# A two-layer state-space and expert kernel: how layer 0's combine weights are transposed and broadcast

## The chip, the cores and the metric

The kernel runs on the 8 cores of one Trainium2 chip. Each core takes one of 8 batch entries (1024 tokens of 128 features) with all the weights, and nothing passes between cores. The metric is the device time of the slowest core, in microseconds (us).

## The reference

Two layers, each a mixer and then a mixture of experts, with a modulated layer norm ahead of each and a gated residual behind it:

```python
h = layernorm(x) * (1 + ca) + sa
x = x + ga * L0_mamba(h)      # 256 inner channels, 16 states, scan over 1024 steps
h = layernorm(x) * (1 + cb) + sb
x = x + gb * L0_moe(h)        # the part that is changed
# layer 1: the same shape, with a 128-channel scan and 8 linear experts, top 2

def L0_moe(xf):               # 8 experts, top 2, plus a shared expert
    probs = softmax(xf @ router_w)
    topw, topi = top_k(probs, 2)
    combine = zeros(n, 8).at[arange(n), topi].add(topw)
    h = silu(einsum('nd,edf->nef', xf, w1))
    routed = einsum('ne,ned->nd', combine, einsum('nef,efd->ned', h, w2))
    shared = silu(gate) * up @ shared_down
    return routed + sigmoid(xf @ shared_gate_w) * shared
```

## The kernel before

Everything is fp32 but for the piece that is changed. The 1024 tokens go through layer 0 in four chunks of 256 (`E0`) and through layer 1 in five of 128, 256, 256, 256 and 128 (`E1`). The work is cut into some 1,400 small tasks: `scan0(p, i)` is one VectorE scan of 256 steps, `product(p)` the product that feeds it, `h1`, `cb` and `second0` are the experts' first matmul, the spread of the combine weights over 128 partitions, and the second matmul. Each engine executes its tasks strictly in its order, and semaphores tie the engines together. The orders are written out in the table `PLANNED` (one list of positions per engine and task name). A second table, `BANKS`, gives the PSUM bank of each use of `mm`, which has four banks; `claim` waits until a bank's last user has let go of it.

Layer 0's expert stage for a chunk runs like this. `logits` on TensorE; 18 small VectorE steps, `route`, which leave nine weights per token in `comb0` (8 experts and the shared gate); then `split`, four more VectorE steps that write the weights as a sum of three bf16 numbers into `comb_parts`; `combT0` on TensorE, which turns them to 96 rows by 256 tokens with a bf16 identity; a ScalarE copy to `combT`; `cb` on TensorE, nine bf16 matmuls per chunk that pick a row with `pick_row` and spread it over 128 partitions; and `hw0`/`hws` on VectorE, which multiply the experts' activations `h_act` by the spread weights. Layer 1's combine weights (`combT1_`) are already transposed in fp32 by TensorE with `ident`.

Layer 0's mixer per chunk: `xs0`, `zs0`, `xdbl0`, `dtpre0`, `dt0`, then `dt` and `dtx` go to memory and come back replicated over partitions (`dt_load0`, `dtx_load0`; `c0` does it for the rows of C), then 16 `product` and 32 `scan0` on VectorE, 16 `hc` on GpSimd, `sums0` on TensorE, `ygate0`, `out0`, `residual0`. Layer 1 is alike: `u1` on GpSimd, `scan1` on VectorE, `sums1`, `cy`, `out1`, `gate1`, `residual1`, then `route(1, c, j)`, `combT1`, `bias1`, `expert1` on TensorE (512 columns of four experts each), and `mix1` on VectorE (one instruction per expert and 128 tokens).

The weights' transfers are issued by `load` on SyncE in the order first, x, conv0, mix0, rows, low, moe0, blk1, x_rest, mods.

Of the kernel before, what the change touches and what calls it, by code (L numbers as in the profile page):

```python
# [92 lines left out]
def tasks():  # L93
# [57 lines left out]
    for f in range(2):  # L151
        for c in range(N1 if f else N0):
# [31 lines left out]
        "fold_blk1": (18,),
        "var_eps": (2, 8, 12, 13, 41, 63, 92, 114, 58, 82, 104, 129, 139, 142, 146, 166, 169),
        "rstd": (3, 9, 14, 16, 42, 64, 94, 115, 59, 83, 105, 130, 140, 144, 148, 167, 170),
        "shift": (4, 11, 15, 17, 43, 65, 95, 116, 60, 84, 106, 131, 143, 145, 149, 168, 171),
# [31 lines left out]
        "silu_h": (95, 106, 112, 118, 120, 160, 162, 168, 171, 173, 217, 218, 225, 230, 231, 259, 260,  # L219
            271, 273, 280),  # L220
        "xz1": (140, 197, 237, 302, 303),
        "abs1": (156, 203, 241, 306, 325),
        "softexp1": (157, 207, 242, 308, 326),
        "softln1": (158, 208, 243, 309, 327),
        "xdbl1": (144, 204, 247, 307, 315),
        "cmat": (143, 200, 264, 314, 322),
# [14 lines left out]
        "stats": (0, 4, 6, 9, 72, 154, 247, 323, 146, 222, 304, 380, 400, 403, 447, 515, 547),
        "aggr": (1, 5, 8, 10, 73, 155, 248, 324, 147, 224, 305, 381, 401, 405, 449, 516, 548),
        "dt0": (7, 37, 64, 149),
        "ygate0": (68, 150, 239, 319),
        "residual0": (71, 153, 246, 322),
        "shared": (132, 216, 299, 375),
        "hws": (135, 217, 301, 376),
        "residual_moe0": (145, 221, 303, 378),
        "product": (13, 14, 17, 20, 23, 26, 29, 32, 35, 39, 42, 45, 48, 51, 54, 57, 60, 63, 67, 74, 77,
# [1505 lines left out]
```

## Time and profile before

| | |
|---|---|
| median of 3 runs | 339.22 us (338.87 to 339.26) |
| the profiled execution, its own time | 339.48 us |
| its span, slowest core | 337.7 us (cores: 334.2 to 337.7) |
| mean granted TensorE clock of that core | 0.741 of full speed |
| VectorE busy | 261.1 us, 77% |
| TensorE busy | 244.1 us, 72% |
| ScalarE, GpSimd busy | 212.1 us, 171.5 us |

The span runs from the first to the last instruction of the slowest core; 1.8 us of the execution's own time lie outside it. Busy shares are means over stages with different limits, so they say which engine to look at and not what a change is worth. The granted clock has two levels here, 1.0 (2.4 GHz) and 0.5 (1.2 GHz).

### The profile page before, as it was taken

The page shows a single profiled execution, that of the slowest core. Times are in us where ns is not written, and L with a number is a line of the kernel's source. Part 1 is how long each engine was busy: PE and PEld are TensorE (multiplying, and loading weights), DVE is VectorE, ACT ScalarE, POOL GpSimd, SP SyncE. Part 2 cuts the span into 40 slices and gives each one's busy share as a digit, 9 for nine tenths or more (in the row PEclk, how much of TensorE's full clock was granted, in tenths as well). Part 3 has the DMA queues.
Part 4 walks back from the last instruction along what each step waited for, and adds up shares of the span by engine and source line. Part 5 has one row for each costly group of instructions (what it writes and reads, how often), then busy time and mean ns, then how long its engine had stood idle before and what let it go on. Part 6 is the DMA issues. An engine that isn't in the chain of part 4 may idle for free. (4 is left out here: it accounts for less than half of the span.)

```text
span 337.7 us, 4451 instructions; the slowest of 8 cores (334.2 to 337.7 us)
## 1 busy us (share of the span) xinstructions
PE 244.1 (72%) x1198; PEld 153.4 (45%) x1198; DVE 261.1 (77%) x648; ACT 212.1 (63%) x445; POOL 171.5 (51%) x231
## 2 busy tenths in 40 slices
PE   5699989964686688876394795867649797094793
PEld 5467656532444555554252473545426352032431
DVE  1012288998899978899989889758889777999677
ACT  1514599894679757689786781877988534262110
POOL 7523676766345566357647235663777233374100
PEclk9585896965599755599878767678969657658559
DMA  5951911556600027340003200024000442000000
GB/s 133 244 176 64 270 41 67 140 177 174 199 5 2 0 93 181 102 112 2 0 0 113 110 1 0 0 54 167 1 2 2 103 166 70 16 1 1 2 16 23
DMA packets 12747, 25.56 MB, mean 76 GB/s; under 512 B 1673, under 2 KB 7473, under 8 KB 12594
## 3 DMA queue, kind: packets, MB, share of 16 engines
q1 hardware_dynamic: 12722, 25.28, 25.9%
q8 instruction: 10, 0.16, 0.2%
q14 instruction: 15, 0.12, 0.1%
HBM read 21.41 MB, written 3.87 MB: 75 GB/s over the span
## 5 line engine op out<-in xcount | busy, mean ns | idle before, releaser
L852 POOL TENSOR_TENSOR sums<-h,c_rep 128x512 f32<-128x512 f32 x64 | 81.1, 1269 | 57.9 <-DVE h L1193 55.3
L1193 DVE TENSOR_TENSOR_SCAN h<-da,carry,u 128x256 f32<-128x256 f32 x96 | 66.7, 732 | 0.2
L984 ACT ACTIVATE da<-dt_rep,pack_mix 128x256 f32<-128x256 f32 x128 | 56.2, 498 | 10.6 <-DVE h L1193 7.3
L1178 DVE TENSOR_TENSOR u<-dtx_rep,b_rep 128x512 f32<-128x512 f32 x64 | 44.0, 691 | 8.4 <-DMA dtx_rep<-dtx 6.1
L873 POOL TENSOR_TENSOR u<-dtx_rep,dt_rep 128x512 f32<-128x512 f32 x16 | 20.5, 1295 | 21.8 <-DVE sums L1209 21.8
L891 ACT ACT_TABLE_LOAD x24 | 30.8, 1283 | 0.4
L913 ACT ACTIVATE xn<-x,shift,rstd 128x128 f32<-128x128 f32 x32 | 14.1, 485 | 26.3 <-POOL shift L826 26.3
L1527 PE MATMUL mm<-sums,state_sum 128*32 128x256 f32 x256 | 23.7, 503 | 7.9 <-POOL sums L852 7.9
L1581 PE MATMUL mm<-hB,pack_moe 128*128 128x256 f32 x80 | 26.8, 473 | 2.2 <-ACT h_act L1032 1.4
L873 POOL TENSOR_TENSOR u<-rep 128x256 f32<-128x256 f32 (+1 forms) x24 | 21.8, 923 | 6.8 <-DVE sums L1209 6.5
L1447 PE MATMUL mm<-ident,xn 128*128 128x128 f32 x32 | 10.2, 414 | 20.8 <-ACT xn L913 18.9
L1605 PE MATMUL mm<-pack_moe,hw 128*128 128x128 f32 x144 | 22.6, 312 | 3.3 <-DVE hw L1254 2.5
L1677 PE MATMUL mm<-pack_blk,hB 128*128 128x512 f32 x32 | 25.0, 926 | 0.0
L1605 PEld LDWEIGHTS mm<-pack_moe,hw 128*128 128x128 f32 x144 | 20.1, 217 | 7.6 <-DVE hw L1254 5.0
L1310 DVE SCALAR_TENSOR_TENSOR x<-mm,comb,x 128x128 f32<-128x128 f32 x64 | 20.0, 346 | 3.3 <-PE mm L1677 2.2
L812 POOL TENSOR_SCALAR var_eps<-mean_var 128x2 f32<-128x2 f32 (+1 forms) x17 | 3.8, 224 | 33.0 <-DVE mean_var L1153 32.7
L1581 PEld LDWEIGHTS mm<-hB,pack_moe 128*128 128x128 f32 x80 | 17.1, 234 | 7.5 <-ACT h_act L1032 2.1
L1209 DVE TENSOR_TENSOR_SCAN sums<-u,carry 128x256 f32<-128x256 f32 (+1 forms) x32 | 19.6, 664 | 1.1 <-ACT u L1002 1.1
L1209 DVE TENSOR_TENSOR_SCAN sums<-b_rep,carry,u 128x256 f32<-128x256 f32 (+1 forms) x32 | 19.7, 663 | 0.9 <-POOL u L873 0.9
L1193 DVE TENSOR_TENSOR_SCAN h<-da,u 128x256 f32<-128x256 f32 x32 | 20.2, 670 | 0.0
L1507 PE MATMUL b_rep<-xdbl,sel_b 33*128 33x256 f32 x32 | 13.3, 562 | 8.5 <-DVE u L1178 8.5
L1146 DVE BATCH_NORM_STATS2 stats<-x 128x6 f32<-128x128 f32 x32 | 7.8, 283 | 13.5 <-DMA x<-in_x 13.1
(181 smaller groups left out, 505.9 us busy)
## 6 DMA issues: line engine op xcount, KB each, us to landing
dt_rep<-dt SPq DMA_DIRECT2D x8, 512.0 KB, 7.1
dtx_rep<-dtx SPq DMA_DIRECT2D x8, 512.0 KB, 8.6
c_rep<-rows SPq DMA_DIRECT2D x4, 512.0 KB, 5.3
dt_rep<-d SPq DMA_DIRECT2D x4, 512.0 KB, 5.0
pack_moe<-in_moe SPq DMA_DIRECT2D x1, 1216.0 KB, 9.7
dt<-dt SPq DMA_DIRECT2D x8, 128.0 KB, 2.2
dtx<-dtx SPq DMA_DIRECT2D x8, 128.0 KB, 3.0
rep<-d SPq DMA_DIRECT2D x4, 256.0 KB, 3.5
```

Source lines behind the costliest of these rows:

```text
L852: pool.tensor_tensor(sums0[:, p % SP0, :, 0:n], h[:, p % HP, :, 0:n], v, ALU.mult).then_inc(s_hc, 1)
L873: pool.tensor_tensor(u1[:, q % UP, :, 0:n], b_rows, dtx_k.unsqueeze(1).to_broadcast([P, 2, n]), ALU.mult).then_inc(s_u1, 1)
L891: act.preload_act_table_set("natural_log_exp_and_others")
L984: ins = act.activation(da0[:, p % DP0, i, 0:n], dt_rep[:, c % 2, n * k:n * k + n], ACT.Exp, scale=a0[:, k, s:s + 1])
L1178: dve.tensor_tensor(u[:, p % UB, :, 0:n], dtx_rep[:, c % 2, n * k:n * k + n].unsqueeze(1).to_broadcast([P, 2, n]), b_rep[:, ip, :, 0:n], A ...
L1193: ins = dve.tensor_tensor_scan(h[:, p % HP, i, 0:n], da0[:, p % DP0, i, 0:n], u[:, p % UB, i, 0:n], carry0[:, ring, i:i + 1] if c else 0.0 ...
L1209: ins = dve.tensor_tensor_scan(sums1[:, q % SP1, i, 0:n], da1(q)[:, i, 0:n], u1[:, q % UP, i, 0:n], carry1[:, ring, i:i + 1] if c else 0.0 ...
L1310: ins = dve.scalar_tensor_tensor(out=x[:, i, :], in0=bank_of("expert1", c, hh, i - v.start)[:, D * e:D * e + D], scalar=comb1[:, i, ee:ee ...
L1527: ins = pe.matmul(v[R * k:R * k + R, CW * m:CW * m + n], state_sum[:], sums0[:, (KPH * b + k) % SP0, i, 0:n], start=False, stop=(ip == IP ...
L1581: ins = pe.matmul(v[:, CW * k:CW * k + n], w1[:, 2 * j + k, :], hB[:, A0[c]:A0[c] + n], start=True, stop=True)
L1605: ins = pe.matmul(acc[:, D * i:D * i + D], src[:, P * i:P * i + P], w2[:, e, :], start=(e == 0 and i == 0), stop=(e == NE), skip_group_che ...
L1677: pe.matmul(v, hB[:, o:o + P], w_e1[:, 4 * hh:4 * hh + 4, :].rearrange("p e d -> p (e d)"), start=True, stop=True).then_inc(s_exp1, 1)
```

## The change

1. `split` goes (16 VectorE instructions), with its three-part buffers, `ident_bf`, `pick_row` and their set-up on GpSimd. `combT0` transposes `comb0` itself in fp32 with `ident` (9 rows in place of 96), ScalarE copies 9 fp32 rows, and `cb` spreads a row with a column of `ident` in fp32, K = 9 in place of 96. VectorE's list is 572 tasks long in place of 588.
2. All five orders and the banks are new. Where it bears on the prediction:
   - SyncE's loads: first, rows, x, conv0, low, mix0, moe0, blk1, x_rest, mods. `c0` of chunk 0 comes ahead of the stores of `dt`, right behind `rows0`.
   - GpSimd, start: `diag_d` (which waits for mix0) stands ahead of the first `shift`; `dtx0` of chunk 0 behind all four chunks' `shift`.
   - ScalarE, start: `neg_a` (waits for mix0) and `low_rank` ahead of the first `norm`; `zs0` and `xs0` of chunk 1 ahead of the first `exp0`.
   - TensorE, start: `low_rank` ahead of `xnT`. VectorE, start: `mods_b` ahead of `dt0` of chunk 0.
   - Seam of the layers: the first `scan1` already follows `scan0` number 54; between `residual0` of chunk 3 and its `route` stand seven more scans of layer 1 and the tasks `cy` and `gate1` of layer 1's chunk 0. Its `mix1` is laid between scans 13 and 16.
   - End: VectorE's last scan is followed by `route` of layer-1 chunks 2, 3 and 4 and then all `mix1` of these three (40 instructions). Before, `route` of chunk 2 stood among the scans.
3. `KEEP_WARM` is filled: behind the wait of a `claim`, and ahead of the task's own work, TensorE runs so many matmuls of `ident` by `ident` (128 by 128, fp32, two instructions each, as in `warm_up`). There are 157 of them at 34 of 158 claims; the largest: 12 ahead of the first `xnT`, 16 ahead of layer 0's second norm's transpose of chunk 0, 14 ahead of chunk 2's, 8 ahead of layer 1's first `xnT`, 7, 6 and 6 ahead of `combT0` of chunks 1, 2 and 3, 11 ahead of `combT1` of chunk 1, 18 ahead of layer 1's `sums1` number 6.

```diff
-PARTS = 3
-NSPLIT = 4
-    each("dve", "split", N0, NSPLIT)
...
-        "load": (1, 0, 2, 4, 3, 8, 9, 5, 6, 7),
+        "load": (2, 0, 3, 1, 5, 8, 9, 4, 6, 7),
...
-KEEP_WARM = ()
+KEEP_WARM = (0, 0, 12, 2, 0, 2, 1, 0, 0, 3, 1, 0, 0, 0, 0, 0, 0, 0, 0, 0, 0, 0, 0, 2, 16, 0, 0, 0, 0, 0, 0, 0,
...
-        combT = sb("combT", [PARTS * R, CW], BF16)
-        ident_bf = sb("ident_bf", [P, P], BF16)
-        pick_row = sb("pick_row", [PARTS * R, R], BF16)
+        combT = sb("combT", [NE + 1, CW])
...
             def combT0(c):
                 v = claim("combT0", c)
-                pe.wait_ge(s_split, NSPLIT * (c + 1))
+                pe.wait_ge(s_route[0], NR0 * (c + 1))
                 for i in range(E0[c] // P):
-                    parts = comb_parts[:, A0[c] // P + i].rearrange("p m e -> p (m e)")
-                    ins = pe.matmul(v[0:PARTS * R, P * i:P * i + P], parts, ident_bf[:], start=True, stop=True)
+                    ins = pe.transpose(v[0:NE + 1, P * i:P * i + P], comb0[:, A0[c] // P + i, :], ident[:])
                 ins.then_inc(s_combT0pe, 1)
...
                 for e in (2 * j, 2 * j + 1) if j < 4 else (NE,):
-                    ins = pe.matmul(v[:, CW * (e % 2):CW * (e % 2) + n], pick_row[:, e:e + 1].to_broadcast([PARTS * R, P]),
+                    ins = pe.matmul(v[:, CW * (e % 2):CW * (e % 2) + n], ident[0:NE + 1, e:e + 1].to_broadcast([NE + 1, P]),
                                     combT[:, 0:n], start=True, stop=True)
```

## Rows read from the trace of the kernel before

**Rows 1.** Busy time of each engine in the span, from the page.

```profile
PE 244.1 (72%) x1198; PEld 153.4 (45%) x1198; DVE 261.1 (77%) x648; ACT 212.1 (63%) x445; POOL 171.5 (51%) x231
```

**Rows 2.** Waits of VectorE after 46 us: waiter, releaser, us, times, longest.

```profile
DVE mx L1342 <- PE mm L1562: 4.2, 4, 2.9
DVE lgs L1338 <- PE mm L1562: 4.1, 4, 1.4
...
DVE hw L1254 <- PE mm L1591: 1.5, 1, 1.5
...
DVE x L1225 <- PE mm L1605: 0.3, 1, 0.3
```

**Rows 3.** Stretches: us, busy us and count per engine, PEclk, DMA share, GB/s.

```profile
214.00:262.00 48.00, 34.81 (x237) 23.44 (x236) 37.60 (x98) 41.32 (x92) 30.18 (x35) 0.83 0.13 40
262.00:311.00 49.00, 30.93 (x142) 15.55 (x144) 41.16 (x133) 20.61 (x61) 21.36 (x31) 0.67 0.20 61
...
sum 291.70, PE 205.53 PEld 124.41 DVE 251.56 ACT 191.47 POOL 146.48; mean PE 29.36 PEld 17.77 DVE 35.94 ACT 27.35 POOL 20.93
```

**Rows 4.** VectorE in order of time around chunk 0's split: start, us, instruction.

```profile
92.56 0.18 DVE L1242 CAST comb_parts<-comb 128x18 bf16<-128x18 f32 x1
...
93.41 1.38 DVE L1193 TENSOR_TENSOR_SCAN h<-da,carry,u 128x256 f32<-128x256 f32 x2
```

**Rows 5.** TensorE, chunk 0: transpose, experts and spreads, with their idle before.

```profile
86.38 0.66 PE L1447 MATMUL mm<-ident,xn 128*128 128x128 f32 x2 [3.99 <-ACT xn L913]
...
88.63 2.05 PE L1581 MATMUL mm<-hB,pack_moe 128*128 128x256 f32 x4
...
98.71 0.39 PE L1591 MATMUL mm<-combT,pick_row 96*128 96x256 bf16 x2
98.94 1.03 PE L1581 MATMUL mm<-hB,pack_moe 128*128 128x256 f32 x4
```

**Rows 6.** VectorE waits of the layers' seam and of layer 1.

```profile
226.58 0.18 DVE L1342 TENSOR_REDUCE mx<-mm 128x2 f32<-128x16 f32 x1 [2.89 <-PE mm L1562]
...
277.17 0.42 DVE L1225 TENSOR_TENSOR x<-x,mm 128x256 f32<-128x256 f32 x1 [1.42 <-PE mm L1669]
...
282.37 1.90 DVE L1310 SCALAR_TENSOR_TENSOR x<-mm,comb,x 128x128 f32<-128x128 f32 x6 [1.69 <-PE mm L1677]
...
324.12 0.17 DVE L1338 TENSOR_TENSOR lgs<-mm,gate_b 128x8 f32<-128x8 f32 x1 [1.20 <-PE mm L1562]
```

**Rows 7.** All engines over the start, SyncE's transfers (SPq) among them.

```profile
2.58 0.43 SPq L611 DMA_DIRECT2D pack_mix<-in_mix  x1
...
5.19 0.41 SPq L621 DMA_DIRECT2D pack_moe<-in_moe  x1
...
9.81 0.20 POOL L826 TENSOR_TENSOR shift<-neg_mean,rstd 128x2 f32<-128x2 f32 x1
9.96 2.78 POOL L768 TENSOR_TENSOR w_conv<-sums 128x256 f32<-128x256 f32 x4
...
14.31 2.61 PE L1460 MATMUL mm<-hA,w_conv 128*128 128x256 f32 x8
...
29.34 0.69 DVE L1160 SCALAR_TENSOR_TENSOR dt<-mm,dt 128x512 f32<-128x512 f32 x1 [5.58 <-ACT dt L971]
...
29.71 2.72 PE L1418 MATMUL mm<-silu_c,sums 128*128 128x1 f32 x12
...
43.12 1.29 DVE L1178 TENSOR_TENSOR u<-dtx_rep,b_rep 128x512 f32<-128x512 f32 x2 [6.14 <-DMA dtx_rep<-dtx]
```

**Rows 8.** Transfers: KB each, median us from issue to landing.

```profile
c_rep<-rows SPq DMA_DIRECT2D x4, 512.0 KB, 5.3
...
pack_mix<-in_mix SPq DMA_DIRECT2D x1, 319.0 KB, 9.2
```

**Rows 9.** TensorE's experts of layer 1 late in the kernel.

```profile
303.94 1.13 PE L1677 MATMUL mm<-pack_blk,hB 128*128 128x512 f32 x2
...
320.59 2.08 PE L1677 MATMUL mm<-pack_blk,hB 128*128 128x512 f32 x2
```

More of the change, by code:

```diff
@@ L162 @@
     "sp": {
-        "load": (1, 0, 2, 4, 3, 8, 9, 5, 6, 7),
+        "load": (2, 0, 3, 1, 5, 8, 9, 4, 6, 7),
         "rows0": (10, 20, 30, 40),
[3 rows of a table removed]
[3 rows of a table added]
         "dt_load0": (16, 17, 26, 27, 36, 37, 46, 47),
[5 rows of a table removed]
-        "store": (69, 71, 72, 73, 74),
[5 rows of a table added]
+        "store": (62, 71, 72, 73, 74),
     },
@@ L178 @@
         "constants_rest": (1,),
-        "w_conv0": (5,),
-        "diag_d": (6,),
-        "fold_out0": (19,),
+        "w_conv0": (6,),
+        "diag_d": (4,),
+        "fold_out0": (18,),
         "fold_moe0": (20,),
         "w_conv1": (7,),
[L184 to L187, printed above, removed]
[8 rows of a table removed]
+        "fold_blk1": (19,),
+        "var_eps": (2, 8, 11, 14, 42, 62, 91, 116, 59, 82, 105, 131, 124, 141, 160, 166, 169),
+        "rstd": (3, 9, 12, 15, 43, 64, 92, 117, 60, 83, 106, 132, 125, 142, 161, 167, 170),
+        "shift": (5, 10, 13, 16, 44, 65, 93, 118, 61, 84, 107, 133, 126, 143, 162, 168, 171),
[8 rows of a table added]
     },
@@ L198 @@
         "silu_c": (0,),
-        "neg_a": (3,),
-        "low_rank": (6,),
-        "norm": (1, 11, 12, 15, 87, 142, 210, 251, 136, 188, 232, 290, 316, 318, 329, 369, 373),
[17 rows of a table removed]
[L219 to L226, printed above, removed]
[8 rows of a table removed]
+        "neg_a": (2,),
+        "low_rank": (1,),
+        "norm": (3, 11, 12, 15, 89, 143, 207, 259, 138, 186, 232, 291, 271, 316, 365, 367, 370),
[17 rows of a table added]
+        "silu_h": (103, 104, 117, 120, 123, 157, 158, 167, 174, 176, 214, 215, 222, 224, 226, 266, 267,
+            277, 279, 280),
+        "xz1": (142, 195, 236, 300, 301),
+        "abs1": (146, 198, 253, 306, 323),
+        "softexp1": (148, 205, 256, 307, 324),
+        "softln1": (149, 206, 257, 308, 325),
+        "xdbl1": (144, 204, 255, 303, 305),
+        "cmat": (145, 197, 260, 304, 338),
[8 rows of a table added]
     },
@@ L237 @@
         "mods_a": (2,),
-        "mods_b": (11,),
+        "mods_b": (10,),
         "neg_a": (3,),
         "gates": (12,),
[L241 to L249, printed above, removed]
[11 rows of a table removed]
-        "split": (99, 100, 101, 102, 185, 186, 187, 188, 275, 276, 277, 278, 350, 351, 352, 353),
[13 rows of a table removed]
-        "route": (81, 82, 83, 84, 85, 86, 87, 88, 89, 90, 91, 92, 93, 94, 95, 96, 97, 98, 167, 168, 169,
[8 rows of a table removed]
+        "stats": (0, 4, 6, 8, 76, 149, 236, 316, 145, 214, 291, 382, 347, 408, 470, 481, 503),
+        "aggr": (1, 5, 7, 9, 77, 150, 237, 317, 146, 215, 292, 383, 348, 409, 471, 482, 504),
+        "dt0": (11, 29, 61, 151),
+        "ygate0": (71, 143, 229, 308),
+        "residual0": (75, 148, 235, 315),
+        "shared": (135, 209, 287, 375),
+        "hws": (138, 210, 288, 378),
+        "residual_moe0": (144, 213, 290, 380),
+        "product": (13, 14, 17, 20, 23, 26, 30, 33, 36, 39, 42, 45, 48, 51, 54, 57, 60, 64, 67, 70, 74,
[24 rows of a table added]
+        "route": (86, 87, 88, 89, 90, 94, 95, 96, 97, 98, 99, 100, 101, 102, 103, 104, 105, 106, 167,
[8 rows of a table added]
     },
@@ L289 @@
         "gate_rows": (12,),
-        "low_rank": (6,),
-        "xnT": (2, 13, 14, 21, 36, 68, 99, 127, 63, 91, 119, 148, 160, 163, 176, 188, 195),
-        "xs0": (4, 5, 15, 16, 18, 19, 24, 27),
-        "zs0": (3, 17, 22, 28),
-        "xdbl0": (7, 20, 30, 42),
+        "low_rank": (2,),
+        "xnT": (3, 13, 14, 21, 36, 68, 98, 128, 63, 91, 119, 154, 135, 166, 180, 183, 187),
+        "xs0": (5, 6, 16, 17, 18, 20, 25, 26),
+        "zs0": (4, 15, 22, 24),
+        "xdbl0": (7, 19, 30, 42),
@@ L306 @@
-        "xz1": (64, 92, 120, 150, 151),
-        "dtpre1": (67, 94, 122, 153, 154),
-        "xdbl1": (66, 96, 125, 155, 158),
-        "cmat": (65, 95, 124, 157, 159),
-        "out1": (146, 152, 166, 185, 190),
-        "combT1": (165, 169, 178, 192, 200),
-        "bias1": (167, 170, 180, 193, 201),
-        "sums1": (126, 134, 145, 149, 156, 162, 179, 183, 186, 187),
-        "expert1": (168, 171, 172, 173, 174, 175, 181, 182, 184, 191, 194, 197, 198, 199, 202, 203),
-        "logits": (37, 69, 100, 128, 161, 164, 177, 189, 196),
+        "combT0": (43, 73, 103, 133),
@@ new lines @@
+        "spread_b": (9, 10, 28, 33, 41, 56, 74, 90),
+        "sums0": (27, 29, 32, 34, 37, 44, 50, 60, 69, 81, 88, 93, 99, 112, 118, 121),
+        "h1": (39, 40, 46, 49, 53, 71, 72, 77, 83, 85, 101, 102, 108, 110, 114, 131, 132, 138, 139,
+            142),
+        "cb": (45, 48, 52, 55, 58, 75, 76, 80, 84, 87, 104, 105, 109, 113, 116, 134, 136, 141, 144,
+            146),
+        "second0": (47, 51, 54, 57, 61, 78, 79, 82, 86, 89, 106, 107, 111, 115, 117, 140, 143, 145, 147,
+            149),
@@ new lines @@
+        "xz1": (64, 92, 120, 155, 156),
+        "dtpre1": (67, 95, 125, 159, 160),
+        "xdbl1": (65, 96, 126, 158, 162),
+        "cmat": (66, 94, 122, 161, 164),
+        "out1": (129, 163, 175, 178, 184),
+        "combT1": (148, 168, 186, 191, 195),
+        "bias1": (150, 169, 189, 193, 196),
+        "sums1": (124, 127, 153, 157, 165, 172, 176, 177, 179, 182),
+        "expert1": (151, 152, 170, 171, 173, 174, 190, 192, 194, 197, 198, 199, 200, 201, 202, 203),
+        "logits": (38, 70, 100, 130, 137, 167, 181, 185, 188),
@@ L505, in adaln_blocks @@
         s_lg, s_route, s_ex = ([sem(f"s_{n}{f}") for f in range(2)] for n in ("lg", "route", "ex"))
-        s_split, s_combT0pe, s_combT0, s_cb, s_h1, s_h1a, s_hw0, s_sh, s_hws, s_sec0, s_x1 = (
-            sem(f"s_{n}") for n in ("split", "combT0pe", "combT0", "cb", "h1", "h1a", "hw0", "sh", "hws", "sec0", "x1"))
+        s_combT0pe, s_combT0, s_cb, s_h1, s_h1a, s_hw0, s_sh, s_hws, s_sec0, s_x1 = (
+            sem(f"s_{n}") for n in ("combT0pe", "combT0", "cb", "h1", "h1a", "hw0", "sh", "hws", "sec0", "x1"))
         s_xz1pe, s_xz1, s_xdbl1pe, s_xdbl1, s_dtpre1, s_abs1, s_softexp1, s_soft1, s_dt1, s_dtx1, s_cmatpe, s_cmat = (
@@ L714, in adaln_blocks @@
         N_CONST0 = 6
-        N_CONST = N_CONST0 + 7 + NE + 3 + SLO + PARTS
+        N_CONST = N_CONST0 + 5 + NE + 2 + SLO
         @block.gpsimd
@@ L735, in constants_rest @@
                 pool.memset(carry1[:], 0.0).then_inc(s_const, 1)
-                pool.memset(comb_parts[:], 0.0).then_inc(s_const, 1)
-                pool.memset(pick_row[:], 0.0).then_inc(s_const, 1)
                 for e in range(NE):
                     pool.memset(rev[:, e:e + 1], float(NE - e)).then_inc(s_const, 1)
-                n = N_CONST0 + 7 + NE
+                n = N_CONST0 + 5 + NE
                 pool.wait_ge(s_const, n)
@@ L744, in constants_rest @@
                                    pattern=[[-1, SHI], [0, R], [-SHI, SLO]], channel_multiplier=1).then_inc(s_const, 1)
-                pool.tensor_copy(ident_bf[:], ident[:]).then_inc(s_const, 1)
                 pool.affine_select(out=order_x[:], in_=order_x[:], compare_op=ALU.not_equal, fill=1.0, base=0,
                                    pattern=[[-1, KPH], [-KPH, R]], channel_multiplier=1).then_inc(s_const, 1)
-                n += 3
+                n += 2
                 for a in range(SLO):
@@ L754, in constants_rest @@
                                        base=-a, pattern=[[-SLO, R]], channel_multiplier=1).then_inc(s_const, 1)
-                    n += 1
-                for k in range(PARTS):
-                    pool.wait_ge(s_const, n)
-                    pool.affine_select(out=pick_row[:], in_=pick_row[:], compare_op=ALU.not_equal, fill=1.0, base=-R * k,
-                                       pattern=[[-1, R]], channel_multiplier=1).then_inc(s_const, 1)
                     n += 1
@@ L1020, in combT0 @@
                 wait(act, s_cb, 5 * c)
-                act.copy(combT[:, 0:E0[c]], bank_of("combT0", c)[0:PARTS * R, 0:E0[c]]).then_inc(s_combT0, 1)
+                act.copy(combT[:, 0:E0[c]], bank_of("combT0", c)[0:NE + 1, 0:E0[c]]).then_inc(s_combT0, 1)
             def silu_h(c, j):
@@ L1230, in residual0 @@
                 add_to_x(span(1, c), bank_of("out0", c), s_x0)
-            def split(c, k):
-                v = span(1, c)
-                parts = [comb_parts[:, v, m, 0:NE + 1] for m in range(PARTS)]
-                if k == 0:
-                    dve.wait_ge(s_route[0], NR0 * (c + 1))
-                    if c == 0:
-                        dve.wait_ge(s_const, N_CONST)
-                else:
-                    dve.wait_ge(s_split, NSPLIT * c + k)
-                (lambda: dve.tensor_copy(parts[0], comb0[:, v, :]),
-                 lambda: dve.tensor_tensor(comb_rest[:, v, :], comb0[:, v, :], parts[0], ALU.subtract),
-                 lambda: dve.tensor_copy(parts[1], comb_rest[:, v, :]),
-                 lambda: dve.tensor_tensor(parts[2], comb_rest[:, v, :], parts[1], ALU.subtract),
-                 )[k]().then_inc(s_split, 1)
             def hw0(c, j):
@@ L1373, in _ @@
                              "scan0": scan0, "scan1": scan1, "ygate0": ygate0,
-                             "residual0": residual0, "split": split, "hw0": hw0, "shared": shared_, "hws": hws, "residual_moe0": residual_moe0,
+                             "residual0": residual0, "hw0": hw0, "shared": shared_, "hws": hws, "residual_moe0": residual_moe0,
                              "cy": cy, "gate1": gate1, "residual1": residual1,
```

15 lines of the change are left out of this document (2 added, 13 removed), and 150 rows, old and new, of tables (KEEP_WARM, PLANNED).

## The prediction

> **What bounds the kernel now.** I read the busy times first [rows 1]. VectorE is the fullest engine, with 261.1 us of 337.7; TensorE has 244.1. Then I read VectorE alone, since every stage feeds it. From 46 us to the end it is busy 251.6 us of 291.7 [rows 3], so 40.1 us are idle. The waits of that stretch are 13 rows, from 4.2 to 0.3 us each, 27.5 us together [rows 2]; the rest is a few hundredths of a microsecond between instructions and the last store. Nearly all of these waits are ended by TensorE, though TensorE has time to spare: the waits are the latency of a chain (norm, transpose, logits, route), not its load. Part of that latency is the clock. The same expert matmuls, four instructions, took 2.05 us at 88.6 us and 1.03 us at 98.9 [rows 5]. So three things can move the end: VectorE's work, its waits, and the time at which its long run of products and scans begins, 43.12 us [rows 7].
>
> The idle share is uneven. From 214 to 262 us, where layer 0 hands over to layer 1, VectorE is idle 10.4 us of 48.0; from 262 to 311 us, 7.8 of 49.0 [rows 3]. In the other 194.7 us it is idle 21.9, or 11%.
>
> **The change part by part.**
>
> Split removed. Four VectorE instructions per chunk take from 92.56 to 93.41 us in chunk 0, 0.85 us [rows 4]; in the three other chunks the next instruction follows a little sooner, some 0.78. Four chunks give 3.2 us. Nothing hides them, since VectorE is the bound there: -3.2. GpSimd's set-up of `pick_row` and `ident_bf` goes too, but its first `shift` will wait for a transfer (below), so that gives nothing.
>
> Spread in fp32. A `cb` of two experts was 0.39 us for two bf16 instructions; in fp32 it is four instructions of 256 columns, and the nearest row of that form is the experts' own, 1.03 us at the full clock and 2.05 at half [rows 5]. That is +0.64 or +1.66 us for each of 16 groups, and half for 4 single ones: TensorE gets 11.5 us more work at the full clock, 30 at half. The cover is the products and scans (2.0 us a pair) which the order puts between the `hw0`. Only one of the 20 `hw` waited for a spread before, 1.5 us [rows 2]. I let a third of the groups show at the cheap price: 6 by 0.64, so about +3 with what covers remain. Its bounds are 0 (all hidden) and 20 by 1.66, or 33, if all show at half clock. The transpose becomes two fp32 instructions, like the norm's, 0.66 us [rows 5]; the copy to `combT` keeps its 256 columns. That is at most 0.4 us a chunk more, behind VectorE's scans.
>
> The start. This is where an order costs something. mix0 was issued at 2.58 us and landed 9.2 us later, at 11.8 [rows 7, 8]. It now stands behind rows and low, one slot ahead of moe0, which was issued at 5.19; so it goes out at about 4.7. If landing takes as long again it lands at 13.9; if it is the transfers ahead that set it, still near 12. I take 13. GpSimd now makes `diag_d`, which needs mix0, ahead of the first `shift`, and ScalarE `neg_a` ahead of `norm`. With 0.6 for `diag_d`, `shift` moves from 9.81 to 13.6, and `w_conv`, 2.78 us long, ends at 16.6 instead of 12.7 [rows 7]. `xs0` started at 14.31 and now can at about 17.4: 3 us late. Some of TensorE's work from there to `dt0` ran at the low clock; with fillers in front I give back 1. VectorE's `mods_b` now stands ahead of `dt0`: TensorE ended it at 29.71 + 2.72 = 32.4, 3.1 us after `dt0` could go at 29.34 [rows 7]; if the spreads of B and `mods_b` run at the full clock, both are ready together. I take 1. That is +3. Against it, `c_rep`, 512 KB [rows 8], leaves the crowd of transfers ahead of the first product. Its own latency, 5.3 us, bounds the gain; as the crowd is five transfers of one size that share the engines, I take a third of it, 1.8. Net +1.2, between -2 and +5. What is late next is the first product, and with it all that VectorE has to do.
>
> The Trainium skill ("DMA: Bandwidth & Descriptors", Two DMAs through the same engine are not ordered) says that within one queue of one DMA engine transfers start in the order of issue. By that, only low's bytes are added ahead of mix0 and it lands near 12, which would make the sum 1 us smaller. The trace has mix0 in one place only, so it does not decide.
>
> The seam and layer 1. Two long waits stand here: 2.89 us for the logits at 226.6, and 1.42 and 1.69 us in the run of `mix1`, where VectorE had nothing but `mix1` and TensorE's experts set the pace [rows 6]. The new order puts seven more scans (two of 256 steps), `cy` and `gate1` between `residual0` and `route` of chunk 3, and lays `mix1` of layer 1's chunk 0 between scans. If these two stretches came down to the 11% of the others, their idle time would be 5.3 and 5.4 in place of 10.4 and 7.8: -7.5. I take -6, as an order that fills gaps on paper leaves some. Bounds: 0 and -12.
>
> The end. The last scan is now followed by 51 small route steps, and 40 `mix1`; TensorE has ten experts to compute behind it. A pair of their instructions took 1.13 us warm and 2.08 cold [rows 9]; VectorE needs about 1.27 for the four `mix1` that use them (1.90 for six [rows 6]). Warm, VectorE sets the pace and the 1.20 us wait for the last logits [rows 6] goes; cold, TensorE does, and ten times 0.8 us are lost. I take -1, between -3 and +8.
>
> Fillers. 157 times two instructions, 0.21 us each filler warm and 0.43 cold by the pitch of the experts' rows halved (half the columns), so 33 to 67 us of TensorE's time. They run behind a claim's wait and ahead of the data's wait. The largest lie in front of norms: TensorE sat idle 3.99 us ahead of chunk 0's second transpose [rows 5], and 16 fillers take 3.4 us warm, which fits, but 6.8 cold, which does not. I cost them at nothing, with that gap as cover.
>
> Sum: -3.2 + 3 + 1.2 - 6 - 1 = -6. The profiled execution took 339.48 us by its own time, 1.8 over its span and 0.3 over the median of the runs. So 339.48 - 6 = 333.5 us, for the median of the runs as well.
>
> **Rivals.**
>
> *Larger gain.* The fillers shorten most waits: the seam and layer 1 give 10, the spreads nothing, the end 2. 339.5 - 3.2 + 1.2 - 12 = 325.5. For it: nearly every wait is TensorE's latency [rows 2]. Against: 27.5 us is all that there is. Chance 0.15.
>
> *Waits only move.* The new order has as many waits as the old one, elsewhere: split and start alone remain, 337.5. Chance 0.14. With a start at its upper bound too, 339.5 - 3.2 + 5 - 2 = 339.3, no change: chance 0.06.
>
> *Slower: TensorE runs cold and becomes late.* The fillers overrun their gaps (16 cold ones by 2.8 us, and 14, 11 and 18 likewise where the gap is shorter), and the spreads cost 1.66 us a group. Half of the 20 groups showing is +16, less 3.2 for the split and 6 for the rest, and +1.2: 347.5. It decides from the point where TensorE adds more than 8 us to VectorE's waits. For it: the clock stands at 0.67 over 262 to 311 us, where TensorE had work for 31 of 49 us [rows 3], so short runs do not hold it. Against: the spreads are work themselves, and 0.83 was granted in the seam at 35 of 48 us. The Trainium skill ("TensorE: Matmul & The Clock Gate", HAM oscillation) says the clock falls in idle gaps between bursts and each next burst starts cold; the trace agrees, with 2.05 us against 1.03 for the same work [rows 5]. Fillers at 34 of 158 claims leave many gaps as they were. Chance 0.25.
>
> **How the numbers follow.** The forecast, 329 to 337 us around 333.5, has 0.40; the larger gain 0.15; moved waits 0.14; no change 0.06; slower 0.25. 0.2% (0.7 us) is about what a measurement of this kernel can tell from no change. Faster is 0.40 + 0.15 + 0.14 = 0.69, same 0.06, slower 0.25. For the range I leave out the lower half of the larger gain and the upper half of the slower case: 326 to 343.
>
> **What would show it.** VectorE's busy time 258 us. First product near 44.3 us, `shift` near 13.6. `cb` in 72 fp32 instructions, four of them in about 1.0 us; `hw` waiting 3 us more in total. The mean clock of the slowest core above 0.741. The wait of `mx` for the logits of chunk 3 below 1 us. VectorE's waits from 46 us on near 23 in place of 27.5. The forecast is wrong if the first product comes after 47 us, if four `cb` instructions mostly take 2 us, or if VectorE waits longer than 30 us.

## The result, and the profile after

The changed kernel takes 349.2 us (median of 4 runs, 346.1 to 350.0) against 339.05 of the kernel before: a ratio of 1.0279 [1.0244, 1.0314] (in brackets its 95% interval), which is 9.5 us of 339.5. I had forecast 333.5 and a range from 326 to 343. Some executions are slow, with one die's cores at a lower clock and ending later: the times here are medians of all executions, while the ratios, and the times that have a count of executions beside them, leave the slow ones out. In the profiled executions the slowest core went from 337.7 to 348.1 us of span, the mean of the eight from 336.2 to 341.2. So half of the loss is on the mean core, and half is that the cores now end up to 10.9 us apart in place of 3.5. The spans and granted clocks of the changed kernel's cores:

```profile
core 2: 337.5 us, clock 0.851
core 3: 348.1 us, clock 0.817
...
core 7: 337.2 us, clock 0.861
```

All rows of after below are of core 3, the slowest. From its page, the busy times (they answer to [rows 1]), and then the groups of the spread, the fillers and the `hw` products, with busy us and mean ns:

```profile
PE 282.0 (81%) x1548; PEld 196.8 (57%) x1548; DVE 262.3 (75%) x632; ACT 217.3 (62%) x449; POOL 170.2 (49%) x225
...
L1357 PE MATMUL mm<-ident 128*128 128x128 f32 x314 | 50.7, 316 | 0.9 <-DVE ddx L1153 0.6
...
L1561 PE MATMUL mm<-combT,ident 9*128 9x256 f32 x72 | 22.9, 442 | 0.3 <-ACT combT L1008 0.2
...
L1225 DVE TENSOR_TENSOR hw<-h_act,mm 128x512 f32<-128x512 f32 x16 | 11.0, 684 | 14.6 <-PE mm L1561 8.6
```

The last row stands out: 16 `hw` products of 11 us of work are now behind 14.6 us of idle time. VectorE's waits after 46 us, the view of [rows 2]:

```profile
DVE hw L1225 <- PE mm L1561: 8.6, 6, 3.2
DVE hw L1225 <- issue: 5.0, 4, 2.9
DVE x L1212 <- PE mm L1639: 3.9, 3, 1.8
...
DVE x L1281 <- PE mm L1647: 1.6, 3, 1.0
...
DVE mx L1313 <- PE mm L1533: 1.2, 2, 0.8
...
DVE lgs L1309 <- PE mm L1533: 0.6, 1, 0.6
```

The list has 19 rows and 35.0 us. Its five `hw` rows make 15.3 of them, where before had 1.5; all the others make 19.7, where before had 26.0. The long waits for logits (2.9 and 1.4 us in [rows 2]) are gone, and a new kind has come in their place. Over all eight cores the mean of the same list is 30.4 us, 14.1 of it for `hw`, against 26.3 and 1.6 before.

Why `hw` waits is seen in TensorE's order of time in chunk 0 (start, us, instruction, idle before), beside [rows 5]:

```profile
102.80 0.38 PE L1540 MATMUL mm<-ident,comb 128*9 128x128 f32 x2 [2.25 <-DVE comb L1334]
105.95 1.93 PE L1498 MATMUL mm<-sums,state_sum 128*32 128x256 f32 x16 [2.77 <-POOL sums L839]
108.01 2.04 PE L1561 MATMUL mm<-combT,ident 9*128 9x256 f32 x4
109.98 2.08 PE L1551 MATMUL mm<-hB,pack_moe 128*128 128x256 f32 x4
111.84 1.92 PE L1575 MATMUL mm<-pack_moe,hw 128*128 128x128 f32 x8
113.69 2.07 PE L1561 MATMUL mm<-combT,ident 9*128 9x256 f32 x4
...
121.57 1.12 PE L1561 MATMUL mm<-combT,ident 9*128 9x256 f32 x4
...
254.68 1.12 PE L1561 MATMUL mm<-combT,ident 9*128 9x256 f32 x4
```

TensorE is idle for 2.25 us while VectorE ends its route, and for 2.77 us more until GpSimd's `sums` are there. The clock fell in this second gap, and TensorE then computes at half clock from 104.5 to 121.6 us, as the row of that stretch shows (us, then busy us and count of PE, PEld, DVE, ACT, POOL, the clock, DMA share, GB/s):

```profile
104.50:121.60 17.10, 15.52 (x65) 9.63 (x65) 13.13 (x21) 11.84 (x22) 8.90 (x7) 0.50 0.01 3
```

A pair of experts costs it a spread, a first and a second product, 2.0 us each: the second spread starts 5.7 us behind the first. VectorE, between the same two `hw`, has far less to do:

```profile
110.52 0.66 DVE L1225 TENSOR_TENSOR hw<-h_act,mm 128x512 f32<-128x512 f32 x1
...
115.87 0.69 DVE L1225 TENSOR_TENSOR hw<-h_act,mm 128x512 f32<-128x512 f32 x1 [2.06 <-PE mm L1561]
...
122.79 0.69 DVE L1225 TENSOR_TENSOR hw<-h_act,mm 128x512 f32<-128x512 f32 x1 [2.92 <-issue]
...
255.90 0.69 DVE L1225 TENSOR_TENSOR hw<-h_act,mm 128x512 f32<-128x512 f32 x1 [1.90 <-PE mm L1561]
```

It worked 3.3 us, waited 2.06, worked 4.0, waited 2.92. With a bf16 spread, which takes 0.6 us at half clock (0.63 in the kernel before, 0.60 in the one with bf16 weights below), in the place of 2.0, TensorE's 5.7 would be 4.3: an estimate. Half clock is not needed for such a wait: in chunk 3, at full clock from 254.68 us on, VectorE still waited 1.90. But most waits have some of it. Over the eight cores the `hw` waits are 112.7 us; 54 of them passed at half clock, and only 19 belong to waits with no half clock at all since the `hw` (or the end of the route) before them.

The seam and layer 1 by windows, the view of [rows 3]:

```profile
226.00:275.00 49.00, 42.26 (x261) 29.26 (x259) 38.47 (x105) 38.26 (x84) 25.11 (x31) 0.88 0.12 40
275.00:322.00 47.00, 34.33 (x255) 25.13 (x255) 42.25 (x131) 24.49 (x72) 26.36 (x38) 0.83 0.20 63
```

The clock is higher with the fillers, 0.88 and 0.83 from 0.83 and 0.67, and in the second stretch VectorE is idle 4.75 us in place of 7.8. In the first it is idle 10.5, as before (10.4), but 4.7 of that are waits for `hw`.

The start, with [rows 7]:

```profile
4.17 0.42 SPq L607 DMA_DIRECT2D pack_mix<-in_mix  x1
...
12.78 0.61 POOL L769 TENSOR_TENSOR diag_d<-order_x,pack_mix 128x256 f32<-128x256 f32 x1 [3.36 <-DMA pack_mix<-in_mix]
13.07 5.49 PE L1357 MATMUL mm<-ident 128*128 128x128 f32 x24
...
13.35 0.20 POOL L813 TENSOR_TENSOR shift<-neg_mean,rstd 128x2 f32<-128x2 f32 x1
...
18.35 0.63 PE L1418 MATMUL mm<-ident,xn 128*128 128x128 f32 x2
...
20.61 1.67 PE L1431 MATMUL mm<-hA,w_conv 128*128 128x256 f32 x7
...
33.89 0.68 DVE L1147 SCALAR_TENSOR_TENSOR dt<-mm,dt 128x512 f32<-128x512 f32 x1
...
45.19 1.29 DVE L1165 TENSOR_TENSOR u<-dtx_rep,b_rep 128x512 f32<-128x512 f32 x2 [7.07 <-DMA dtx_rep<-dtx]
```

`shift` is where I put it, but TensorE's 12 fillers (24 instructions) ran at half clock, 5.49 us, past the end of the norm (15.97), so the transpose began at 18.35 and `xs0` 6.3 us later than before. From `dt0` to the first product it is 11.3 us in place of 13.8. On this core the product is 2.1 us late; over the eight cores it is 43.3 against 43.0.

### The profile page after: what moved, and what is told of

The parts are those of the page before. It is cut to its first block, busy times and chain, and to the rows that moved or that the text cites. A ratio compares the mean times of both kernels' runs of the same rounds, so it can differ in the third digit from the quotient of the medians.

```text
span 348.1 us, 5100 instructions; the slowest of 8 cores (337.2 to 348.1 us)
## 1 busy us (share of the span) xinstructions
PE 282.0 (81%) x1548; PEld 196.8 (57%) x1548; DVE 262.3 (75%) x632; ACT 217.3 (62%) x449; POOL 170.2 (49%) x225
## 4 chain that ended last, share of the span: by engine, by line
PE 44%; DVE 31%; issue 10%; ACT 7%; POOL 4%; DMA 2%; SPq 1%; DVEq 1%; POOLq 0%; ACTq 0%
DVE h L1180 10%; PE mm L1575 6%; PE mm L1561 5%; PE mm L1647 4%; PE mm L1551 4%; DVE x L1281 3%; DVE sums L1196 3%; PE mm L1357 3%; PE mm L1498 3%; DVE u L1165 3%; DMA sums<-in_low 2%; POOL sums L839 2%; PE mm L1431 2%; PE b_rep L1478 2%; ACT da L971 2%
## 5 line engine op out<-in xcount | busy, mean ns | idle before, releaser
L1357 PE MATMUL mm<-ident 128*128 128x128 f32 x314 | 50.7, 316 | 0.9 <-DVE ddx L1153 0.6
L1357 PEld LDWEIGHTS mm<-ident 128*128 128x128 f32 x314 | 46.8, 229 | 5.3 <-issue 3.6
L1498 PE MATMUL mm<-sums,state_sum 128*32 128x256 f32 x256 | 23.6, 502 | 13.3 <-POOL sums L839 13.3
L1575 PEld LDWEIGHTS mm<-pack_moe,hw 128*128 128x128 f32 x144 | 23.2, 241 | 7.5 <-issue 2.7
L1575 PE MATMUL mm<-pack_moe,hw 128*128 128x128 f32 x144 | 25.7, 336 | 1.8 <-DVE hw L1240 1.7
L1551 PE MATMUL mm<-hB,pack_moe 128*128 128x256 f32 x80 | 25.7, 461 | 1.4 <-ACT h_act L1019 0.9
L1561 PE MATMUL mm<-combT,ident 9*128 9x256 f32 x72 | 22.9, 442 | 0.3 <-ACT combT L1008 0.2
L1647 PE MATMUL mm<-pack_blk,hB 128*128 128x512 f32 x32 | 20.6, 772 | 2.7 <-DVE x L1281 2.2
L900 ACT ACTIVATE xn<-x,shift,rstd 128x128 f32<-128x128 f32 x32 | 14.0, 484 | 14.1 <-POOL shift L813 14.0
L1225 DVE TENSOR_TENSOR hw<-h_act,mm 128x512 f32<-128x512 f32 x16 | 11.0, 684 | 14.6 <-PE mm L1561 8.6
L1498 PEld LDWEIGHTS mm<-sums,state_sum 128*32 128x32 f32 x256 | 8.0, 131 | 24.0 <-POOL sums L839 16.0
L1551 PEld LDWEIGHTS mm<-hB,pack_moe 128*128 128x128 f32 x80 | 16.3, 222 | 7.4 <-issue 2.9
```

What stands on the lines that cost most here:

```text
L1357: pe.matmul(mm[:, b, 0:P], ident[:], ident[:], start=True, stop=True)
L1498: ins = pe.matmul(v[R * k:R * k + R, CW * m:CW * m + n], state_sum[:], sums0[:, (KPH * b + k) % SP0, i, 0:n], start=False, stop=(ip == IP ...
L1551: ins = pe.matmul(v[:, CW * k:CW * k + n], w1[:, 2 * j + k, :], hB[:, A0[c]:A0[c] + n], start=True, stop=True)
L1561: ins = pe.matmul(v[:, CW * (e % 2):CW * (e % 2) + n], ident[0:NE + 1, e:e + 1].to_broadcast([NE + 1, P]), combT[:, 0:n], start=True, stop ...
L1575: ins = pe.matmul(acc[:, D * i:D * i + D], src[:, P * i:P * i + P], w2[:, e, :], start=(e == 0 and i == 0), stop=(e == NE), skip_group_che ...
L1647: pe.matmul(v, hB[:, o:o + P], w_e1[:, 4 * hh:4 * hh + 4, :].rearrange("p e d -> p (e d)"), start=True, stop=True).then_inc(s_exp1, 1)
```

## The experiments

Three theories stood after the result. S: the fp32 spread makes TensorE late for `hw`, most of all at half clock. F: the fillers stand in the way of TensorE's work. O: the new order puts the waits where they cost most. The rows below are VectorE's waits after 46 us on the slowest core. The means of waits are over the eight cores of the profiled execution and count from the first product on, so that a late start is not counted as a wait: before has 1.6 us for `hw` and 24.8 for all else, the changed kernel 14.1 and 16.7. Ratios are to the kernel before on the same chip; times of different chips are compared by their ratios, and ratios are turned into us at 339.5.

**No fillers.** The changed kernel with `KEEP_WARM = ()`.

> The changed kernel with an empty KEEP_WARM; all else as changed. Theory F (the fillers hold TensorE when it is needed: they cost the time): at or below 343 us. Theory S (the fp32 spread on TensorE, above all at half clock, keeps VectorE's hw waiting): 348 to 353 us, since the clock falls back to about 0.75 and the spreads take 2 us a group more often. Theory O (the new order itself): within 1.5 us of the changed kernel's 349.2.

Measured: 360.7 us, 1.0617 [1.0568, 1.0666]. It is slower by another 11.5 us, so F is refuted for this order, and S had the sign but not the size. The clock of the cores fell to 0.72 to 0.75. Waits of its slowest core:

```profile
DVE hw L1221 <- PE mm L1557: 11.3, 7, 3.4
...
DVE mx L1309 <- PE mm L1529: 5.5, 4, 2.9
DVE x L1208 <- PE mm L1635: 5.1, 4, 1.8
```

The mean of `hw` hardly moves (14.8), though the mean clock went from 0.83 to 0.74. The other waits rise from 16.7 to 27.3, and the first product comes at 48.5 in place of 43.3. Without its fillers the new order costs still more.

**The order of before, with the fp32 spread.** The changed code with the planned positions of before, no split and no fillers.

```
-        "split": (99, 100, 101, 102, 185, ...),
-                    ins = pe.matmul(..., pick_row[:, e:e + 1].to_broadcast([PARTS * R, P]),
+                    ins = pe.matmul(..., ident[0:NE + 1, e:e + 1].to_broadcast([NE + 1, P]),
```

> The order, banks and empty KEEP_WARM of the kernel before, with split gone and the transpose and spread in fp32: one part of the change alone. Theory S: slower than before, 342 to 348 us, with waits of hw above 8 us where before had 1.5. Theory O or F: 336 us, as VectorE is rid of 3.1 us of split and nothing else has moved.

Measured: 353.5 us, 1.0393 [1.0339, 1.0447]. The fp32 spread alone, in an order that had hidden the bf16 one, costs more than the whole change: S is right in kind and too low in size, and O is not needed for a loss.

```profile
DVE hw L1221 <- PE mm L1557: 10.1, 8, 2.5
DVE hw L1221 <- issue: 4.2, 4, 2.0
```

The mean of `hw` is 15.3 us (before 1.6), the other waits 25.6 (before 24.8).

**The new order, with the split.** The positions, banks, start and fillers of after; the three-part split stays on VectorE, behind `route`.

```
+        "split": (...),     # each behind its chunk's last route step
-                    ins = pe.matmul(..., ident[0:NE + 1, e:e + 1].to_broadcast([NE + 1, P]),
+                    ins = pe.matmul(..., pick_row[:, e:e + 1].to_broadcast([PARTS * R, P]),
```

> The changed kernel's orders, banks and fillers, with the three-part bf16 split back, its four steps right behind the last route step of each chunk. Theory S: 340 to 343 us (the changed kernel less some 12 us of hw waits, plus 3 for the split). Theory O or F: 351 to 353 us.

Measured: 341.9 us, 1.0073 [1.0035, 1.0111], with `hw` at 2.5. Most of the loss goes with the fp32 spread; the rest, +2.5 us, belongs to the order and its fillers.

**The new order, bf16 weights.** The changed kernel, but `combT` is rounded to bf16 and spread with a bf16 identity: 36 instructions for 72, and no split. Layer 0's combine weights are rounded to 8 bits.

```
-        combT = sb("combT", [NE + 1, CW])
+        combT = sb("combT", [NE + 1, CW], BF16)
```

> The changed kernel, with the transposed weights copied to bf16 (one part, so the combine weights are rounded to 8 bits) and spread by 36 bf16 instructions with a bf16 identity: nothing but the cost of the spread on TensorE is taken away. Theory S: 336 to 341 us, waits of hw below 4 us. Theory O or F: 347 us or more.

Measured: 339.0 us, 0.9937 [0.9894, 0.998]. The type of the spread's two operands is worth 0.034 of the ratio, or 11.6 us. From its list of groups, and its waits (its `hw` product is L1227):

```profile
L1563 PE MATMUL mm<-combT,ident_bf 9*128 9x256 bf16 x36 | 7.9, 305 | 0.3 <-ACT combT L1010 0.2
```

```profile
DVE hw L1227 <- PE mm L1563: 3.0, 3, 1.5
DVE hw L1227 <- issue: 2.1, 2, 1.1
```

**The order of before, with the fillers.** Before, with the 157 fillers of after ahead of the claims of the same names.

```
+KEEP_WARM = (0, 0, 12, 2, 0, 2, 1, ...)
```

> The kernel before, whole, with only the 157 fillers, each put at the claim of the same name. Fillers helped by 11.5 us in the new order, which was laid out with them. Theory F+ (fillers help wherever waits are TensorE's latency): 333 to 337 us. Rival (they help only where the order leaves gaps of their size; elsewhere they are in the way): 339 to 345 us.

Measured: 347.2 us in each of two executions, beside 339.5 of before (the median of all four is 352.5). That is 7.7 us slower, without an interval; both expectations were too low. The clock rose, to 0.80 to 0.85, and VectorE waits longer:

```profile
DVE sums L1209 <- issue: 9.8, 3, 5.2
DVE x L1225 <- PE mm L1669: 6.0, 2, 5.1
DVE mx L1342 <- PE mm L1562: 5.5, 3, 3.0
```

The first product comes 2.9 us sooner (40.1 us in the mean), but the waits grow by 9.3. One of the three waits of the first row, with TensorE's work ahead of it:

```profile
257.48 3.70 PE L1386 MATMUL mm<-ident 128*128 128x128 f32 x16 [0.45 <-ACT xdbl L1047]
261.11 1.26 PE L1540 MATMUL mm<-sums,state_sum 128*32 128x256 f32 x16
262.59 2.68 DVE L1209 TENSOR_TENSOR_SCAN sums<-u,carry 128x256 f32<-128x256 f32 x4 [3.69 <-issue]
```

Eight fillers, 16 instructions, stand ahead of the matmuls that read `sums`. The scan, which waits for its buffer of `sums` to be read, starts right behind these, 3.69 us late. So the same fillers save 11.5 us in one order and cost some 8 in another: a filler that runs while TensorE's own work is due is late work.

**The split on GpSimd.** Before, with the split's four steps per chunk on GpSimd.

```
-    each("dve", "split", N0, NSPLIT)
+    each("pool", "split", N0, NSPLIT)
```

> The kernel before with the four split steps moved to GpSimd, at the place in its order where it waits for the scans behind the route: VectorE loses the same 3.1 us of split, TensorE keeps its bf16 spread. If the split's removal is worth what the prediction said (3.2 us) and only the fp32 spread lost it, 335.5 to 337.5 us. If VectorE's 3 us are given back elsewhere anyway (slower GpSimd steps ahead of the transpose, waits of hw): 338.5 to 340.

Measured: 338.5 us, 0.9986 [0.9966, 1.0006]. That is the second expectation. VectorE lost 2.7 us of work and got 2.4 us of waits (3.0 more for `hw`, 0.6 less elsewhere). GpSimd ends the split 1.15 us behind the route and VectorE did so 0.86 behind it, which is too little for 3.0 us; the rest, as I read it, is that VectorE now comes sooner to an `hw` that TensorE has to feed. This does not price the removal by itself; the pair with bf16 weights below does.

**More fillers ahead of chunk 0's transpose.** After, with 10 fillers at `combT0` of chunk 0, where TensorE was idle 2.25 us.

```
-... 2, 16, 0, 0, 0, 0, 0, 0, 0, ...
+... 2, 16, 0, 0, 0, 0, 0, 10, 0, ...
```

> The changed kernel with 10 fillers ahead of combT0 of chunk 0, where it has none and TensorE sat idle 2.25 us and then 2.77 us; the clock fell at 104.5 us, right behind. If the half clock is what makes the fp32 spreads show, chunk 0's waits of hw (some 6 us) fall to 1 to 2 us and the time to 345 us; if the spreads' own work is enough, nothing or 1 us changes (348 to 349.5).

Measured: 346.9 us in one execution, no interval (the median of all four is 351.5). In this execution, the profiled one, the mean of `hw` fell from 14.1 to 9.4 and the mean core ended VectorE's work at 335.6 in place of 338.9; chunk 0's `hw` waits, 2.1 to 6.0 us without the ten fillers, were 1.2 to 2.8. So the half clock is a good part of these waits. Whether the time follows stays open: 346.9 lies within the 346.1 to 350.0 of the changed kernel.

**The new order, split on GpSimd.** After's order and fillers, bf16 spread, split on GpSimd.

> The changed kernel's orders and fillers, bf16 spread of three parts, and the split on GpSimd: 337.5 to 340 us (new order with the split on VectorE 341.9, less 3); 341 or more if GpSimd is too late for the transpose.

Measured: 341.95 us, 1.0077 [1.0048, 1.0106], the same as with the split on VectorE. Again 2 us more of `hw` (4.6 against 2.5) stand against the 3.0 us of work that VectorE saved.

**The order of before, bf16 weights.** The other half of the pair: before's order, no fillers, no split, `combT` rounded to bf16 (8 bits of the weights).

> The orders, banks and start of before, no fillers, no split; combT is rounded to bf16 and spread in two bf16 instructions a pair (the combine weights of layer 0 are rounded to 8 bits). Against e2 only the type of the spread differs, against e6 the split is gone and not moved. If S is right (the fp32 spread is what costs): hw waits fall from 15.3 us in e2 back to about 2, and the time is 336 to 337, before less the 3.2 us of split. Rival, that VectorE's waits take back what is taken from VectorE (the waits are TensorE's latency, so whatever VectorE does less it waits more): 338 to 340, no change.

Measured: 338.75 us, 0.9962 [0.9937, 0.9987]. The waits are those of S: `hw` falls from 15.3 to 3.6, and the time by 14.6 us. Against before the time is the rival's, no change worth the name: of the 3.2 us that I had priced 1.3 reach the end. VectorE's mean busy time falls by 2.4 us and its waits rise by 0.8. The set-up of `pick_row` on GpSimd went too, and the first product came 1.2 us sooner in the profiled execution, so 1.3 is not the price of the four steps alone.

**No fillers at the start.** After, with the 12 ahead of the first transpose set to 0.

```
-KEEP_WARM = (0, 0, 12, 2, ...
+KEEP_WARM = (0, 0, 0, 2, ...
```

> The changed kernel less the 12 fillers ahead of its first transpose; all other fillers stay. If these fillers are late work (5.49 us at half clock, the transpose 2.4 us later than its norm): first product 1.5 to 2.4 us sooner on the cores where they ran at half clock, and the time 346.8 to 347.8. Rival, that they buy the full clock for what follows, in which they are paid back: the first product stays within 0.5 us or comes later, and the time is 349 to 351.

Measured: 351.6 us, 1.0319 [1.0268, 1.037]. It does not gain, so my reading of the start rows as a plain loss is wrong: without them the mean first product is at 44.9, not 43.3. As I read it, they delay one transpose and speed up what follows. VectorE's other waits rise too (16.7 to 21.1); why the start reaches that far I can't show.

**bf16 weights, no fillers.** The kernel of the fourth experiment with `KEEP_WARM = ()`.

> e5 (the new order with combT rounded to bf16) without any filler. In the changed kernel the fillers were worth 11.5 us. If they are worth that because TensorE is late with the fp32 spread, they are worth less here, where the spread is a third of the work: 341 to 345 against e5's 339. If they are worth it because the new order is laid out for their clock wherever TensorE ends a wait: 348 to 352.

Measured: 351.3 us, 1.0332 [1.0267, 1.0396]. The fillers are worth 13.4 us with the cheap spread, 11.5 with the dear one, so it is not the dear spread that needs them.

**Two parts.** Before with two bf16 parts in place of three, so two split instructions per chunk; the weights keep 16 bits.

```
-PARTS = 3
-NSPLIT = 4
+PARTS = 2
+NSPLIT = 2
```

> The kernel before with its split in two parts in place of three: two instructions a chunk go from VectorE, 8 in all, 1.6 us by the rows of before; the combine weights keep 16 bits. Nothing else changes. If work taken from VectorE at that place shows in full: 337.8, ratio 0.995. If waits take it back: ratio 0.999 to 1.001.

Measured: 339.0 us, 0.9974 [0.9952, 0.9997]: 0.9 us, between the two expectations. It is ahead of both kernels, though its interval all but touches no change, and gives up least for it. The lowest ratio is that of the new order with bf16 weights, 0.9937, whose weights keep 8 bits; its interval overlaps that of the old order with them.

The ratios in one table:

| order, fillers | three-part split | bf16 weights, no split | fp32 |
|---|---|---|---|
| before, none | 1 | 0.9962 | 1.0393 |
| before, with | 347.2 us in two executions | | |
| after, none | | 1.0332 | 1.0617 |
| after, with | 1.0073 | 0.9937 | 1.0279 |

From bf16 to fp32 the time rises by 14.6, 9.7 and 11.6 us, row by row. From before to after by way of the middle column: the split's removal -1.3 us, the order with its fillers -0.8, the fp32 spread +11.6, together +9.5. The -0.8 is within the intervals of the two ratios that it is taken from.

## Why the prediction was wrong

**The step that failed: "Spread in fp32 ... about +3".** The price of one group was right at either clock: 1.12 us warm and 2.04 to 2.07 cold, where I had 1.03 and 2.05. The share was wrong. I let a third of the groups show. (A third of them, 6 by 0.64, is 3.8 and not 3; the slip is small beside the rest.) The runs give +11.6 us in this order, +9.7 in it without fillers and +14.6 in the old one: within the bounds of 0 and 33, but three to five times my value. Taken warm, all 16 groups at 1.12 less 0.39 and 4 single ones at 0.69 less 0.28 make 13.3 us, so the loss is as large as if nearly every group showed at the cheap price; no run parts the cheap groups from the dear. The fault was to hold the extra of a group against VectorE's 2.0 us of cover, as if TensorE had nothing else there. What decides, as the rows read, is the whole round of a pair: 5.7 us on TensorE against VectorE's 3.3 cold, and warm, with spreads at 121.57 and 124.62, 3.05 us against 2.6 of work between the `hw`.

The clock has a part in the size of each wait, which I had left to the rival. In chunk 0 the `hw` waits of a core are 5.9 to 6.0 us where half clock was granted for two thirds of the stretch from the route's end to the last `hw`, and 2.1 to 2.3 where for 0.45 of it; in chunk 3 they are 6.3 at a share of 0.57 and 1.7 at none. It is not the whole of it: with no fillers the mean clock was 0.74 in place of 0.83, and the mean of `hw` 14.8 in place of 14.1.

The Trainium skill ("TensorE: Matmul & The Clock Gate", HAM oscillation) says that the clock falls in gaps and that the burst behind a gap starts cold. The trace agrees for the longer of two gaps: behind 2.25 us the transpose still ran at full clock, 0.38 us; behind 2.77 us four instructions took 2.04 us that take 1.12 at 121.6. I had cited it for the rival alone; the first groups of chunk 0 belonged under it in the forecast too.

**Split removed, -3.2.** The removed work was priced well (the steps are 2.9 us on the mean core), but it is worth 1.3 us at the end. "Nothing hides them" was wrong: in the old order VectorE's waits rose by 0.8 us without the split and by 2.4 with it on GpSimd. The reason, as I read it, is that these waits are ended by chains that don't run on VectorE.

**VectorE's busy time 258 us.** It is 262.3, more than before. The new order puts other route steps beside GpSimd's work. VectorE in chunks 1 and 3, with GpSimd's instructions of the same moments:

```profile
148.20 1.27 POOL L839 TENSOR_TENSOR sums<-h,c_rep 128x512 f32<-128x512 f32 x1 [0.52 <-DVE h L1180]
148.43 1.07 DVE L1318 SCALAR_TENSOR_TENSOR pick<-lgs,rev 128x16 f32<-128x16 f32 x1
...
238.90 2.34 DVE L1318 SCALAR_TENSOR_TENSOR pick<-lgs,rev 128x16 f32<-128x16 f32 x1
240.47 0.73 POOL L847 TENSOR_TENSOR ddx<-ddx,zs 128x256 f32<-128x256 f32 x1
```

A step of 0.17 us lasts 1.07 and 2.34, and ends within 0.04 us of GpSimd's instruction (149.47 and 149.50; 241.20 and 241.24). Layer 0's route steps take 16.05 us of the mean core in place of 13.04, layer 1's 13.63 in place of 15.33; with `mix1` and `hw` (0.6 and 0.7 more) this takes back most of the 2.9 of the split. Before had one such step in layer 0, of 0.75 us, and two in layer 1, of 0.71 and 1.31 us (289.62 and 292.83 us), which are gone.

**The start, +1.2.** On the mean core +0.3, on the slowest +2.1, inside -2 to +5. `mix0` landed by 12.78 (I took 13) and `shift` came at 13.35 (13.6). With `c_rep` out of the crowd the way from `dt0` to the product is 2.5 us shorter on core 3 (I had taken 1.8). That fillers in front only help was wrong for the transpose they delayed and right on the whole.

**The seam and layer 1, -6.** This part held on the rows it was read from. The logits of chunk 3 no longer make VectorE wait (2.89 us before); without `hw`, its waits are 4.0 us in the seam and 2.3 from 275 to 315, against 9.1 and 5.8 before. But it is not what the order is worth. With the cheap spread the order and its fillers together gave -0.8 us, and with the split +2.5, where my terms for start, seam and end add to -5.8. In the latter kernel the mean waits fell by 4.3 us (26.4 to 22.1), but VectorE's busy time rose by 2.9, the first product came 1.0 later and the cores spread to 9.0 us.

**The end, -1.** On core 3 it cost: VectorE's waits behind 315 us are 5.4 in place of 3.5 behind 311. TensorE was at half clock until 336.6 us, for about half of the ten pairs of instructions that I had priced with +8 if all were cold:

```profile
323.74 2.08 PE L1647 MATMUL mm<-pack_blk,hB 128*128 128x512 f32 x2
...
329.03 2.08 PE L1647 MATMUL mm<-pack_blk,hB 128*128 128x512 f32 x2
...
332.89 4.67 PE L1647 MATMUL mm<-pack_blk,hB 128*128 128x512 f32 x6 [0.38 <-DVE x L1212]
```

Core 7 ends 10.9 us sooner with the same program; its wait of `x` L1212 for `mm` L1639 is 0.2 us and not 3.9.

**Fillers at nothing.** They are worth -11.5 us against the same order without them, and some +8 in the old order. Cost alone was looked at, and neither of these numbers stands in the sum.

**The rival.** "TensorE runs cold and becomes late", 347.5, came nearest. It put the spread at +16, where +11.6 was measured. TensorE added 12.5 us to the mean `hw` waits, over its threshold of 8, though all waits together rose by 4.1 only, as the others fell. Its other half, fillers overrunning their gaps, does not decide in this order, as the run without them shows, and is seen in the old one. Of the three marks I had set for a wrong forecast one stood, VectorE's waits over 30 us; the first product did not pass 47, and four `cb` mostly took 1.12 us and not 2, so the rival's reason, whole spreads at half clock, holds for a part of the waits only. By its terms the forecast missed 8.6 us in the spread, 1.9 in the split and 5.0 in the order, 15.5 of the 15.7 (each measured term has an interval of some 1.5 us to either side).

Left open: why the cores drift apart. In the profiled executions the spans differ by 9 to 13 us with fillers and by 2.4 to 6.7 without, and granted clocks by up to 0.08. Over all executions that the ratios use the spans differ by 4.4 to 15.1 us with fillers (median 8.9) and by 1.8 to 8.7 without (median 4.8). What starts the drift was not tried.

## What to carry to other kernels

When work is added to an engine with time to spare, compare its whole round of a loop with the round of the engine that waits, at the clock of that place, and not the extra with the cover. If TensorE's round is the longer one, expect the extra to show in every round, and behind an idle stretch of TensorE at the cold price. Fillers are part of an order: they can't be judged, moved or left out apart from it, and the slowest core, not the mean one, shows what they are worth.
